# Graph attention and a mixture of experts: the start in another order, and a last turn with one chunk

**Profiler page.** How to read it: one execution, slowest core, us unless ns; L and a number is a source line. 1 busy time by engine, 2 the same in 40 slices (tenths; PEclk the granted TensorE clock), 3 DMA queues, 4 the chain that set the end, 5 groups by cost and what they waited for, 6 DMA issues and landing times. The chain is left out here.

```text
span 1839.9 us, 31087 instructions
## 1 busy us (share of the span) xinstructions
PE 1701.5 (92%) x8828; PEld 1407.0 (76%) x8829; DVE 1547.8 (84%) x3584; ACT 1260.8 (69%) x2098; POOL 802.1 (44%) x580
## 2 busy tenths in 40 slices
PE   3999999999999999999999983989999999999994
PEld 3777777778778778778778863878888888888884
DVE  4899889789788887987989876878888888888883
ACT  3367578468477586685777652868878778788883
POOL 1000004224324413412522356777667677666775
PEclk9999999999999999999999986999999999999997
DMA  7743324324324334234233256566656566565664
GB/s 241 230 150 100 119 70 137 116 93 150 112 100 139 122 115 143 95 118 141 92 110 107 84 170 236 121 110 115 120 98 125 99 107 121 99 124 95 115 92 51
DMA packets 156874, 224.56 MB, mean 122 GB/s; under 512 B 14448, under 2 KB 131824, under 8 KB 156784
## 3 DMA queue, kind: packets, MB, share of 16 engines
q1 hardware_dynamic: 104080, 152.64, 25.8%
q0 software_dynamic: 52704, 70.83, 21.9%
HBM read 131.53 MB, written 91.87 MB: 121 GB/s over the span
## 5 line engine op out<-in xcount | busy, mean ns | idle before, releaser
L623 PE MATMUL acc<-arena 128*128 128x512 f32 x3072 | 787.1, 408 | 48.6 <-DVE arena L999 44.3
L623 PEld LDWEIGHTS acc<-arena 128*128 128x128 f32 x3072 | 577.5, 191 | 200.8 <-DVE arena L999 51.7
L1704 POOL DMA_INDIRECT out<-bytes,token x280 | 466.3, 1665 | 197.7 <-issue 106.6
L563 POOL DMA_INDIRECT lists<-xrow,pos x224 | 287.5, 1284 | 584.8 <-DVE xrow L1214 519.9
L788 ACT ACTIVATE arena<-q,faint 128x1024 fp32r<-128x1024 f32 x256 | 294.5, 1150 | 235.2 <-DVE q L992 231.8
L992 DVE SCALAR_TENSOR_TENSOR q<-r_row,bent,bytes 128x1024 f32<-128x1024 f32 x256 | 325.5, 1272 | 2.3 <-DMA r_row<-row_terms 2.1
L999 DVE SCALAR_TENSOR_TENSOR arena<-q,faint,arena 128x1024 fp32r<-128x1024 f32 x256 | 326.0, 1274 | 0.0
L1787 ACT ACTIVATE relu<-ps_a,bias 128x512 f32<-128x512 f32 x280 | 193.4, 691 | 70.4 <-DVE bias L1828 39.1
L1861 DVE TENSOR_TENSOR a_lo<-relu,a_hi 128x512 fp32r<-128x512 f32 x280 | 192.7, 688 | 36.9 <-ACT a_hi L1789 28.9
L1789 ACT ACTIVATE a_hi<-ps_a,bias 128x512 fp32r<-128x512 f32 x280 | 192.0, 686 | 0.0
L1752 PE MATMUL ps_y<-arena,a_hi 128*128 x1120 | 181.9, 284 | 0.0
(11 more groups left out here) (230 smaller groups left out, 2523.6 us busy)
## 6 DMA issues: line engine op xcount, KB each, us to landing
bytes<-lists SPq DMA_DIRECT2D x70, 520.0 KB, 5.0
xbuf<-x SPq DMA_DIRECT2D x56, 512.0 KB, 4.0
xres<-x SPq DMA_DIRECT2D x32, 512.0 KB, 5.3
xrow<-adjT SPq DMA_DIRECT2D x32, 512.0 KB, 4.5
out<-xres SPq DMA_DIRECT2D x32, 512.0 KB, 3.0
xT_tok<-xT SPq DMA_DIRECT2D x56, 256.0 KB, 3.7
r_row<-row_terms SPq DMA_DIRECT2D x16, 512.0 KB, 4.4
out<-bytes,token POOLq DMA_INDIRECT x280
```

The lines of the kernel that those rows point to most:

```text
L563: pool.indirect_dma_start(A["lists"], bass.IndirectOffsetOnAxis(ap=pos_of(g)[:, u, k:k + 1].bitcast(U32), axis=0), rows_of(n)[:, u % QUAD, ...
L623: done = pe.matmul(acc[a][:, :], gs[:, s, cols], ps[:, n % PRING, ins], start=(s == 0 and i == 0), stop=(s == SLOTS - 1 and i == 2), skip_ ...
L1704: pool.indirect_dma_start(A["out"], bass.IndirectOffsetOnAxis(ap=token[:, s, h, u:u + 1].bitcast(U32), axis=0), y[:, s, h, u, :], None, bo ...
```

**Old kernel.**

| what | before |
|---|---|
| time, median of 3 (lowest to highest) | 1841.03 us (1840.86 to 1844.64) |
| profiled execution, its span | 1841.91 us, 1839.9 us |
| TensorE busy in the span | 1701.5 us |
| VectorE busy in 29 to 45 us, 45 to 64 us, 100 to 150 us | 12.05, 19.00, 49.85 us |
| TensorE busy in the same stretches | 0.37, 18.78, 46.37 us |
| one `convert`, `weigh`, `to_lo` on VectorE in 45 to 60 us | 0.68, 1.28, 1.28 us |
| busy after 1827 us | GpSimd alone |

**Computes.**

```python
def _L0_gnn_ref(x, adj, W, a):                     # on _layernorm(x)
    h = jnp.matmul(x, W)
    s1 = jnp.einsum('bnf,f->bn', h, a[:Fout, 0])
    s2 = jnp.einsum('bnf,f->bn', h, a[Fout:, 0])
    e = jax.nn.leaky_relu(s1[:, :, None] + s2[:, None, :], negative_slope=0.2)
    attention = softmax(jnp.where(adj[None, :, :] > 0, e, NEG_BIG), axis=-1)
    return jax.nn.elu(jnp.matmul(attention, h))

def _L0_ffn_ref(features, ...):                    # on _layernorm(x)
    top_w, top_i = jax.lax.top_k(softmax(router(features)), 2)
    h1 = relu(features @ expert_w1 + expert_b1)
    h2 = relu(h1 @ expert_w2 + expert_b2)
    expert_out = h2 @ expert_w3 + expert_b3
    return sum(expert_out[top_i] * softmax(top_w))

x = x + _L0_gnn_ref(_layernorm(x), adj, W, a)
x = x + _L0_ffn_ref(_layernorm(x), ...)
```

**Change tried.** At the start the weights are centred ahead of the token statistics. Four adjacency pieces are converted before the scores, eight before the loop. The row terms of the first half are spread to all partitions by eight matmuls with a broadcast column and the identity, and copied from PSUM. They are still stored, and the second half is loaded back; the pieces from 8 on are loaded behind that. Step 0 of the low part comes ahead of the second weighing. In the last turn only the first chunk is computed and added; its 512 rows are split into two halves of 256, which take the places of the two chunks.

```diff
-        EARLY = 4
+        EARLY = 2 * STAGES
...
             sp.dma_start(A["out_pad"], e[:, :, :]).then_inc(zero_saved, 16)
+            for p in range(STAGES, 2 * STAGES):
+                load_adj(p)
             save_rows(0)
-            load_rows(0, 0)
-            for p in range(STAGES, STAGES + EARLY):
+            load_rows(0, 1)
+            for p in range(2 * STAGES, STAGES + EARLY):
                 load_adj(p)
-            load_rows(0, 1)
...
+            def spread_rows():
+
+                pe.wait_ge(cols_ready, C_ROW)
+                for tile in range(HT):
+                    done = pe.matmul(acc[tile // QUAD][:, tile % QUAD * P:(tile % QUAD + 1) * P],
+                                     r_col[:, tile:tile + 1].to_broadcast([P, P]), t.ident[:, :], start=(tile % QUAD == 0),
+                                     stop=True, skip_group_check=True)
+                done.then_inc(rows_spread, 1)
...
+            spread_rows()
             turn_rows_terms(0)
...
             scale_group(0, 0)
             group_hi(0, 0)
+            to_hi(0)
             scale_group(0, 1)
             group_hi(0, 1)
-            to_hi(0)
-            scale_group(0, 2)
...
+            dve.wait_ge(wmean_ready, 1)
+            for k in range(KF):
+                dve.tensor_tensor(wac[:, k, :], w[:, k, FEAT:PW], X0[:, FEAT:PW], ALU.subtract).then_inc(wc_ready, 1)
+                dve.tensor_tensor(wc[:, k, 0:FEAT], w[:, k, 0:FEAT], X0[:, 0:FEAT], ALU.subtract).then_inc(wc_ready, 1)
             for tile in range(QUAD):
                 token_stats(0, tile)
-            dve.wait_ge(wmean_ready, 1)
-            for k in range(KF):
-                dve.tensor_tensor(wc[:, k, 0:FEAT], w[:, k, 0:FEAT], X0[:, 0:FEAT], ALU.subtract).then_inc(wc_ready, 1)
-                dve.tensor_tensor(wac[:, k, :], w[:, k, FEAT:PW], X0[:, FEAT:PW], ALU.subtract).then_inc(wc_ready, 1)
...
+            for p in range(STAGES):
+                convert(p)
             score_copy(0)
             token_rstd(0)
             score(0)
             score_top(0)
             relative(0)
             row_bounded(0)
-            convert(0)
             token_scale(0)
             token_mean(0)
             token_bias(0)
+            for p in range(STAGES, STAGES + 2):
+                convert(p)
+            dve.wait_ge(rows_spread, 1)
+            for i in range(HT // QUAD):
+                dve.tensor_copy(r_row[:, 0, i * QW:(i + 1) * QW], acc[i][:, :]).then_inc(rows_copied, 1)
+            weigh(0)
+            group_lo(0, 0)
+            to_lo(0)
+            weigh(1)
             row_copy(0)
-            for p in range(1, STAGES):
+            for p in range(STAGES + 2, EARLY):
                 convert(p)
-            group_lo(0, 0)
-            weigh(0)
-            weigh(1)
             group_lo(0, 1)
...
-                    if n < STEPS:
+                    if 0 < n < STEPS:
                         to_lo(n)
...
+        def alone(c):
+
+            return isinstance(c, int) and c == TURNS - 1
+
+        def block_of(c, h):
+
+            if not alone(c):
+                return h, slice(0, CHUNK), slice(0, CHUNK)
+            return 0, slice(h * CHUNK // PAIR, (h + 1) * CHUNK // PAIR), slice(0, CHUNK // PAIR)
+
+        def tiles_of(c, h):
+
+            if not alone(c):
+                return h, range(CU)
+            return 0, range(h * CU // PAIR, (h + 1) * CU // PAIR)
...
-                for h in range(PAIR):
+                for h in range(1 if alone(c) else PAIR):
                     before = [pool.value_load(t.adds_i[0:1, i, bass.ds(c * PAIR + h, 1)], min_val=1,
...
-            pool.wait_ge(added[0], (TURNS + 1) // 2 * TU * 16)
+            pool.wait_ge(added[0], ((TURNS + 1) // 2 * TU - CU) * 16)
```

**After the run.** New time over old: 0.9955, so close to no change.

The changed kernel took 1832.77 us (median of 20 runs, 1828.89 to 1841.4), the kernel before 1840.59 us beside it (20 runs, 1834.71 to 1846.96). The ratio is 0.9955, with a 95% interval of 0.9945 to 0.9966: by the ratio 8.3 us faster, between 6.3 and 10.1 (7.8 by the medians). The forecast was 1830.4 us with a range of 1826.5 to 1833.5.

What follows compares the result with a forecast made beforehand. The prediction took the kernel to be bound, where touched, by the start until VectorE's rate is TensorE's and by GpSimd's last scatter-adds: 1841.0 - 10.2 (end) - 0.5 (start) = 1830.4 us, range 1826.5 to 1833.5.

Steps and rivals of the forecast that it cites:

- end term: GpSimd's last scatter-adds: dropping the last turn's idle second chunk ends the kernel 10.2 us earlier; halving the matmuls moves nothing.
- The new wait at the start: VectorE, start: piece 8, issued near 40.3 us, lands 4 to 6 us later, so step 0's early gain is lost.
- The size of the start: Start until VectorE's rate is TensorE's: 0.5 us faster in sum, between 4 faster and 3 slower.
- the end of the second low part: VectorE, start: after waiting for piece 8, about 49.5 us, where it was 47.95.
- four conversions (2.7 us): VectorE, loop: four conversions, 2.7 us, leave the loop, late, where VectorE was full.
- Step 0 as 3 us of work: TensorE, start: step 0 can start near 36 instead of 45.22 us, but is only 3 us of work.
- The sum: Whole kernel: 1841.0 less 10.2 at the end and 0.5 at the start gives 1830.4 us.

**Why the prediction was right or wrong.**

**The main cause: four scatter-adds at the end.** The kernel ends with GpSimd's chain of scatter-adds, on which nothing else runs. Dropping the last turn's idle second chunk takes the last scatter-add from the eighth of the turn to the fourth, 1832.55 - 1822.39 = 10.2 us of the trace before. With only these four scatter-adds left out, and every matmul kept, the kernel took 1829.72 us against 1841.39 (ratio 0.9935, interval 0.9917 to 0.9954); with the whole new last turn and the old start it took 1829.48 (0.9932, 0.9914 to 0.9950). The forecast's end term of 10.2 us was right, and so was its reason in the main, that GpSimd's backlog and not the rows of the last chunk holds the first of the last scatter-adds: VectorE finished these rows 6.1 us ahead of it after the change and 3.5 us before, and the wait stayed, 3.27 us after and 3.32 before. The forecast had GpSimd busy with the turn before; it is so only up to this wait, and in the wait it stands idle until the scatter-adds ahead are complete.

**The new wait at the start: right.** The forecast had step 0 of TensorE early, near 36 us (measured 37.05), and its gain lost, since the load of adjacency piece 8 now stands behind the row copy, the store of the row terms and the load of the other half. It put that load near 40.3 us; it was issued at 40.56, and VectorE waited 5.24 us for the piece. The cause is shown by moving the loads of pieces 8 and 9 ahead of the store: the wait went, and TensorE's step 6 (its seventh step of attention, for which it waits for VectorE in every trace) started at 64.59 instead of 68.66 us. The store moves only 8 KB, and yet the load behind it, which waits for it to be complete, was issued 1.96 us later. The Trainium skill ("DMA: Bandwidth & Descriptors", the section on the anatomy of one DMA) puts a fixed cost of about 2.0 us on a DMA, most of it the receipt of the write. It states this for transfers that GpSimd issues; the store here is issued by SyncE, and its 1.96 us agree.

**The size of the start: wrong.** The forecast summed the start to 0.5 us faster. It put the end of the second low part near 49.5 us, 1.5 us later than before, and let four conversions (2.7 us) that leave the loop pay this back; the two would make 1.1 us faster, and the forecast doesn't say how it came to 0.5. Both terms were off. The low part ended at 50.65 us, 2.7 us later than before: the forecast had a row with 6.3 us from issue to landing, expected 4 to 6 for piece 8 and reckoned with 4, and VectorE could start on it 5.2 us after its issue (40.56 to 45.76 us). The conversions gave back nothing that shows: behind the first two steps, TensorE's waits for VectorE's low parts sum to 30.5 us after (44.1 less 8.4 and 5.2) and to 30.7 before (44.3 less 13.6). VectorE was full where they fell away, 49.85 of the 50 us from 100 to 150 before, but TensorE waited for it there only 2.8 us in all, and from 106.92 to 138.64 us, where three of the four conversions lay, not once that the profile shows (the fourth started at 140.28). Its few waits stayed as they were (the longest 1.23 us before, 1.19 after). So TensorE did not follow VectorE's pace here, as the remark under the table of the profile before would have it; a busy engine was taken for a limiting one. With the new start alone the kernel took 1842.97 us against 1841.39, ratio 1.0009 (0.9997 to 1.0021): the start costs 1.6 us, between 0.6 gained and 3.9 lost, where 0.5 gained was forecast, with a range from 4 gained to 3 lost. That it costs time is what the traces say, 2.7 us at step 6; the whole times alone don't exclude a small gain.

**Step 0 as 3 us of work: wrong.** It took 5.23 us, and the first step before took as long (45.22 to 50.4 us). TensorE ran both at half clock (1.2 of 2.4 GHz), as the last part shows. It changed little: in either kernel TensorE was waiting for VectorE again by step 6, and the shift there, 2.7 us, is VectorE's.

**The sum.** 10.2 us gained at the end, by the trace before, and 1.6 lost at the start, by the new start alone, make 8.6; the measured ratio says 8.3 (6.3 to 10.1). That these meet so closely is in part luck: the new last turn measured alone gained 12.5 us (9.2 to 15.8), which less 1.6 would be 10.9, and intervals of several microseconds cover both. The gain missed the forecast's 10.7 us by 2.4, and the start's term is off by 2.1 us (the run alone) to 3.2 (the 2.7 us of the traces). The time still fell into the forecast's range, since the end's term is the larger one and was right.

**What stays open.** At the matmul that turns the row terms of the second batch, the trace after is 4.6 us behind the one before, more than at the end. Most of the excess is the clock, not the start. In the trace after, one step ahead of it (step 8) took 4.58 us, partly at half clock; in the trace before no step from 6 to 9 took more than 3.03, and its half-clock stretch lies in steps 10 to 13, behind which TensorE waits for VectorE in any case. The two other traces with the old start have one slow step too (4.58 and 4.59 us), and they reach this matmul at 140.15 and 140.37 us; the two with the new start as made reach it at 143.20 and 142.88. Compared so, the new start is 2.5 to 3.1 us behind, as at step 6, and within the interval of the whole time. From there to the same matmul of the eighth batch the kernels with the new start were quicker, in the main by the clock (table below). Whether the new start has a part in that, three traces of each start cannot tell; it was not followed further.

**What to carry to other kernels.**

Look first at what runs alone at the end: four scatter-adds to padding rows, 1.54 us each with 0.30 us between them and a wait of 3.06 us ahead, were worth more than all the reordering, and matmuls that were halved there were worth nothing that the runs show. When work at the start is brought forward, follow the next input as well: a load queued behind a store waits for whatever that store waits for (here piece 8 was issued at 40.56 us, and at 28.64 with its load ahead of the store), and one early step of TensorE was paid for with the next one. Work taken out of a busy engine is a gain only where another engine waits for it.

**What the runs showed of the hardware that was not expected.**

**The page's clock row says full speed where the matmuls say half.** TensorE's granted clock in the kernel after, by stretches (busy us and count of each engine, then PEclk, DMA share and GB/s):

```profile
core 0: us, PE busy (x) PEld busy (x) DVE busy (x) ACT busy (x) POOL busy (x), PEclk, DMA share, GB/s
...
37.00:40.00 3.00, 2.94 (x7) 2.40 (x8) 3.00 (x5) 2.97 (x5) 0.00 (x0) 0.50 0.03 8
...
47.00:51.00 4.00, 0.30 (x1) 0.30 (x2) 4.00 (x5) 3.13 (x3) 0.00 (x0) 0.50 1.01 355
51.00:54.00 3.00, 3.00 (x8) 2.33 (x8) 3.00 (x4) 1.15 (x1) 0.00 (x0) 0.50 0.91 333
...
57.00:60.00 3.00, 3.00 (x15) 2.49 (x14) 3.00 (x4) 3.00 (x6) 0.00 (x0) 1.00 0.72 233
```

From 37 to 54 us the clock is 0.50 (1.2 GHz, the lower of its two levels), but for part of the idle time, and step 0 takes 5.23 us for 12 matmuls, 436 ns each; once it is 1.00, 24 of them take 5.81 us, 242 ns each. The trace before shows 1.00 from its first microsecond. Yet there the 32 passes of the first scores took 6.99 us, 218 ns each, and 16 of the same shape at 68.82 us took 1.84, 115 ns each. The traces hold no clock record before 32 us (after) or about 51 us (before), and the row is filled with 1.00 until the first one. So the start of both kernels ran at half clock, and at the start the durations are to be believed. In the kernel after, the clock had risen after the spreading matmuls, and it fell again in the 5.2 us in which TensorE stood idle behind them. The Trainium skill ("TensorE: Matmul & The Clock Gate", "What's actually happening") has it that "the default state is throttled, and activity releases the throttle"; the durations at the start agree.

**Half clock comes back in mid-kernel, and goes with much of the spread between these traces.** From the matmul that turns the row terms of the second batch (the landmark) to that of the eighth, six traces of kernels whose code there is the same, but for a conversion or two at its beginning, took:

| kernel | us from landmark to landmark | us of it at half clock |
|---|---|---|
| before | 793.1 | 23.9 |
| last turn alone | 790.2 | 17.1 |
| scatter-adds alone | 790.0 | 17.1 |
| pieces ahead | 788.2 | 13.7 |
| start alone | 786.5 | 13.7 |
| after | 785.3 | 10.2 |

Between the first and the last row 13.7 us more at half clock go with 7.7 us more time, 0.56 us for each. The clock is not all of it: two traces with 13.7 us at half clock differ by 1.7 us. This is where the trace after, 4.6 us behind at 143 us, came to be 3.2 ahead at the eighth batch (928.51 against 931.69 us). Read from that pair alone, the start would have looked like a gain.
